# Two convolution layers in split fp16 products instead of fp32

## The edit

The second and fourth layers get a function of their own. Weights are scaled by a power of two found at run time and split into an fp16 high part and an fp16 rest; so is the normalized image: ScalarE writes `up_hi` in fp16 and the same values in fp32 as `exact`, and GpSimd writes `up_lo`, the difference, in fp16. TensorE sums high x high, low weight x high and high x low for each tap. The second form of the strip (`down_hi`, `down_lo`) is made by six fp16 copies on VectorE. The fp16 tiles have four buffers each. The constant part of the fourth layer is computed for four row groups only (first, two inner ones, last). The bias of the second layer is left out of its convolution and added in the Fourier layer's last add and in the group statistics. The semaphores of both layers are made once and count on.

```diff
-        group_scalars(nc, B, keep, 0, dram["x1"])
-        conv_phase(nc, B, t, keep, "l1", dram["x1"], dram["x2"], (t["w1"],), COL_B1)
-        group_scalars(nc, B, keep, 1, None)
+        group_scalars(nc, B, keep, 0, dram["x1"], None)
+        conv16_phase(nc, B, t, keep, "l1", dram["x1"], dram["x2"], (t["w1"],), None)
+        group_scalars(nc, B, keep, 1, None, COL_B1)
         fourier_phase(nc, B, t, keep, dram["x2"], dram["both"], dram["x3"])
-        group_scalars(nc, B, keep, 2, dram["x3"])
-        conv_phase(nc, B, t, keep, "l3", dram["x3"], dram["h"], (t["w3_p"], t["w3_d"]), COL_DWB)
+        group_scalars(nc, B, keep, 2, dram["x3"], None)
+        conv16_phase(nc, B, t, keep, "l3", dram["x3"], dram["h"], (t["w3_p"], t["w3_d"]), COL_DWB)
...
+def conv16_phase(nc, B, t, keep, tag, src, dst, weights, bias_col):
...
+        raw = [sb(f"raw{k}", [P, GS + 2, W]) for k in range(LB)]
+        exact = [sb(f"exact{k}", [P, GS + 1, W]) for k in range(2)]
+        up_hi = [sb(f"up_hi{k}", [P, (GS + 1) * PW], FP16) for k in range(LB)]
+        up_lo = [sb(f"up_lo{k}", [P, (GS + 1) * PW], FP16) for k in range(LB)]
+        down_hi = [sb(f"down_hi{k}", [P, GS * PW], FP16) for k in range(LB)]
+        down_lo = [sb(f"down_lo{k}", [P, GS * PW], FP16) for k in range(LB)]
+        res = [sb(f"res{k}", [P, GS * W]) for k in range(2)]
...
+        @block.sync
+        def _(sp):
+            sp.dma_start(wt[:, :, :, :], weights[0]).then_inc(w_in, 16)
+            sp.dma_start(eye[:, :], t["eye"]).then_inc(w_in, 16)
+            if fused:
+                sp.dma_start(factor[:, :, :, :], weights[1]).then_inc(w_in, 16)
+                sp.dma_start(ind[:, :, :], t["ind"]).then_inc(w_in, 16)
+                sp.dma_start(ind_w[:, :], t["ind_p"]).then_inc(w_in, 16)
+                sp.dma_start(ind_f[:, :], t["ind_d"]).then_inc(w_in, 16)
...
+            for k in range(LB):
+                load(0, k * GS, k)
+            per = STRIPS // LB
+            with sp.Fori(0, BODIES - 1) as m:
+                b, g0 = sp.snap(m // per), sp.snap(m % per * (LB * GS))
+                next_b, next_g0 = sp.snap((m + 1) // per), sp.snap((m + 1) % per * (LB * GS))
+                for k in range(LB):
+                    sp.wait_ge(res_ready[k % 2], (2 * m + (2 * M0 + k // 2 + 1)) * NT + 1)
+                    store(b, g0 + k * GS, k % 2)
+                    load(next_b, next_g0 + k * GS, k)
+            for k in range(LB):
+                sp.wait_ge(res_ready[k % 2], (2 * (M0 + BODIES - 1) + k // 2 + 1) * NT + 1)
+                store(B - 1, (STRIPS - LB + k) * GS, k % 2)
...
+        @block.scalar
+        def _(act):
+            act.wait_ge(w_ready, was_ready + 1)
+            with act.Fori(0, BODIES) as m:
+                b = act.snap(m // (STRIPS // LB))
+                for k in range(LB):
+                    n = m * LB + k
+                    act.wait_ge(loaded[k], (m + (M0 + 1)) * 16)
+                    act.wait_ge(strip_done, n + (N0 + 1))
+                    act.wait_ge(lo_done, n + (N0 + 1))
+                    act.sem_inc(act_passed, 1)
+                    for out in (inside(up_hi[k][:, :]), exact[k % 2][:, :, :]):
+                        for first, last, off in ((0, 3 * C, 1), (3 * C, P, 0)):
+                            ins = nc.scalar.activation(out[first:last, :, :], raw[k][first:last, off:off + GS + 1, :],
+                                                       ACT.Identity, bias=n_bias[first:last, bass.ds(b, 1)],
+                                                       scale=n_scale[first:last, bass.ds(b, 1)])
+                        ins.then_inc(up_done, 1)
+        @block.gpsimd
+        def _(pool):
+            with pool.Fori(0, BODIES) as m:
+                for k in range(LB):
+                    n = m * LB + k
+                    pool.wait_ge(up_done, n * 2 + (N0 * 2 + 2))
+                    pool.sem_inc(pool_passed, 1)
+                    nc.gpsimd.tensor_tensor(inside(up_lo[k][:, :]), exact[k % 2][:, :, :], inside(up_hi[k][:, :]),
+                                            ALU.subtract).then_inc(lo_done, 1)
...
+            pe.wait_ge(w_ready, was_ready + 1)
+            with pe.Fori(0, BODIES) as m:
+                for k in range(LB):
+                    n, h, u = m * LB + k, k % 2, m * 2 + k // 2
+                    pe.wait_ge(pad_ready, n + (N0 + 1))
+                    pe.wait_ge(res_ready[h], u * NT + (M0 * 2 * NT + 1))
+                    for j in range(NT):
+                        for kx in range(3):
+                            for wts, tiles in ((w_hi, (up_hi, down_hi)), (w_lo, (up_hi, down_hi)), (w_hi, (up_lo, down_lo))):
+                                for half in range(2):
+                                    rows = tiles[half][k][:, 2 * j * PW:(2 * j + 2) * PW].rearrange("p (g w) -> p g w", w=PW)
+                                    ins = nc.tensor.matmul(ps[half * HALF:(half + 1) * HALF, h, j, :],
+                                                           wts[:, half, kx, :], rows[:, :, kx:kx + W],
+                                                           start=(kx == 0 and wts is w_hi and tiles[0] is up_hi),
+                                                           stop=(kx == 2 and tiles[0] is up_lo))
+                        ins.then_inc(tile_done[h], 1)
+        @block.vector
+        def _(dve):
+            link = Chain(dve, setup, was_set)
+            for k in range(LB):
+                for tile in (up_hi, up_lo):
+                    link(nc.vector.memset(tile[k][:, :], 0.0))
+            link(nc.vector.memset(ones[:, :], 1.0))
+            dve.wait_ge(w_in, WEIGHTS_IN)
+            flat = wt[:, :, :, :].rearrange("p a k m -> p (a k m)")
+            if fused:
+                link(nc.vector.tensor_tensor(wt[:, :, :, :], wt[:, :, :, :], factor[:, :, :, :], ALU.mult))
+            link(nc.vector.tensor_reduce(size[:, 0:1], flat, axis=AX.X, op=ALU.max))
+            link(nc.vector.tensor_reduce(size[:, 1:2], flat, axis=AX.X, op=ALU.min))
+            link(nc.vector.tensor_scalar(size[:, 1:2], size[:, 1:2], -1.0, 1e-30, ALU.mult, ALU.max))
+            link(nc.vector.tensor_tensor(size[:, 0:1], size[:, 0:1], size[:, 1:2], ALU.max))
+            dve.sem_inc(to_pe, 1)
+            dve.wait_ge(from_pe, was_asked + 1)
+            link(nc.vector.tensor_reduce(size[0:1, 1:2], ps[0:1, 0, 0, 0:P], axis=AX.X, op=ALU.max))
+            link(nc.vector.tensor_scalar(size[0:1, 2:3].bitcast(U32), size[0:1, 1:2].bitcast(U32), 0x7F800000, None,
+                                         ALU.bitwise_and))
+            link(nc.vector.reciprocal(size[0:1, 3:4], size[0:1, 2:3]))
+            dve.sem_inc(to_pe, 1)
+            dve.wait_ge(from_pe, was_asked + 2)
+            link(nc.vector.tensor_scalar(size[:, 4:5], ps[:, 0, 1, 0:1], 1.0 / (UP * UP), None, ALU.mult))
+            link(nc.vector.tensor_scalar(size[:, 5:6], ps[:, 0, 1, 1:2], UP, None, ALU.mult))
+            link(nc.vector.tensor_scalar(flat, flat, size[:, 5:6], None, ALU.mult))
+            link(nc.vector.tensor_copy(w_hi[:, :, :, :], wt[:, :, :, :]))
+            link(nc.vector.tensor_tensor(w_lo[:, :, :, :], wt[:, :, :, :], w_hi[:, :, :, :], ALU.subtract))
...
+            def below(n, k):
+                dve.wait_ge(up_done, n * 2 + (N0 * 2 + 1))
+                nc.vector.tensor_copy(down_hi[k][:, :], up_hi[k][:, 0:GS * PW]).then_inc(whole_done, 1)
+                dve.wait_ge(lo_done, n + (N0 + 3))
+                nc.vector.tensor_copy(down_lo[k][:, :], up_lo[k][:, 0:GS * PW]).then_inc(whole_done, 1)
+                dve.wait_ge(whole_done, n * 2 + (N0 * 2 + 2))
+                for part in (slice(0, C), slice(3 * C, P)):
+                    nc.vector.tensor_copy(down_hi[k][part, :], up_hi[k][part, PW:(GS + 1) * PW])
+                    ins = nc.vector.tensor_copy(down_lo[k][part, :], up_lo[k][part, PW:(GS + 1) * PW])
+                ins.then_inc(pad_ready, 1)
+            def finish(n, u, k, m):
+                h = k % 2
+                dve.wait_ge(stored[h], (u + 2 * M0) * 16 + 1)
+                odd = m % (STRIPS // LB)
+                for j in range(NT):
+                    dve.wait_ge(tile_done[h], (u + 2 * M0) * NT + (j + 2))
+                    if j == NT - 1:
+                        dve.sem_inc(strip_done, 1)
+                    o = res[h][:, j * 512:(j + 1) * 512]
+                    if fused:
+                        at = odd if (k == 0 and j == 0) else odd + 1 if (k == LB - 1 and j == NT - 1) else 1
+                        add = inner[:, bass.ds(at, 2), :].rearrange("p g w -> p (g w)")
+                    else:
+                        add = raw[k][:, 1 + 2 * j:3 + 2 * j, :].rearrange("p g w -> p (g w)")
+                    nc.vector.scalar_tensor_tensor(o, ps[:, h, j, :], size[:, 4:5], add, ALU.mult, ALU.add) \
+                        .then_inc(res_ready[h], 1)
+                dve.wait_ge(res_ready[h], (u + (2 * M0 + 1)) * NT + 1)
+                for j in range(NT):
```

(151 more changed lines are left out.)

## The program it belongs to

```python
def reference(x, ...):                       # x: (16, 32, 256, 256) fp32
    x = x + _L0_conv_ref(_gn(x), ...)        # norm over 4 x 4 tiles, prelu, 3x3 conv in each tile
    x = x + _L1_conv_ref(_gn(x), W, b)       # 3x3 conv, 32 -> 32 channels, plus bias
    x = x + _L2_conv_ref(_gn(x), alpha, w)   # 2-D fractional Fourier transform, magnitude and angle, 1x1 conv
    x = x + _L3_conv_ref(_gn(x), ...)        # 1x1 conv, depthwise 3x3 conv (h), batch norm, gelu, offsets,
    return x                                 # bilinear sampling of _gn(x)

def _gn(v, G=16, eps=1e-5):                  # mean and variance of each image over pairs of channels
    ...
    return ((g - m) / jnp.sqrt(s + eps)).reshape(v.shape)
```

## Where the time went without the edit

| what | us |
|---|---|
| time of the kernel, median | 11,314.47 |
| profiled execution, its own time | 11,317.22 |
| its span in the trace | 11,315.4 |
| TensorE busy | 9,733.2 (86%) |
| VectorE busy | 8,621.2 (76%) |
| ScalarE busy | 7,437.7 (66%) |
| GpSimd busy | 3,534.7 (31%) |
| matmuls of the three convolutions (all l_ps, L506) | 3,962.5 |
| VectorE's add behind them in l0 and l1 (L594), 1024 | 755.8, 748 ns each |
| VectorE's add behind them in l3 (L591), 512 | 354.2, 692 ns each |
| VectorE's statistics (L600), 1536 | 949.5, 681 ns each |
| making `inner`: VectorE (L571), 8 | 18.2, 2,342 ns each |

### Profiler output for the unedited kernel

One profiled execution on the slowest core, in us unless ns is written; L12 is line 12 of the kernel. 1 busy time (PEld: TensorE's weight loads), 2 busy tenths in 40 slices (PEclk: granted clock), 3 DMA queues, 4 the chain that ended last, 5 costly groups with the idle time before them and its releaser, 6 DMA issues. The chain is left out here.

```text
span 11315.4 us, 128383 instructions
## 1 busy us (share of the span) xinstructions
PE 9733.2 (86%) x41051; PEld 3702.5 (33%) x41052; DVE 8621.2 (76%) x9340; ACT 7437.7 (66%) x5134; POOL 3534.7 (31%) x1156
## 2 busy tenths in 40 slices
PE   0499998999969999999999999995899995666665
PEld 0133332333324444444444444441233332222222
DVE  9777775555557888888888888885555559999999
ACT  0477776787837777777777777772678774454544
POOL 0377771000012222222222222220000007777777
PEclk9999999999989999999999999997999998888888
DMA  9566665666623666666666666667666658777776
GB/s 376 219 227 231 226 231 198 228 230 229 224 65 104 209 210 211 211 210 209 208 208 208 208 209 210 210 210 237 223 228 230 229 211 287 272 273 272 273 275 227
DMA packets 776454, 2532.40 MB, mean 224 GB/s; under 512 B 62048, under 2 KB 464608, under 8 KB 595808
## 3 DMA queue, kind: packets, MB, share of 16 engines
q1 hardware_dynamic: 776416, 2531.95, 65.1%
HBM read 1583.79 MB, written 947.91 MB: 224 GB/s over the span
## 5 line engine op out<-in xcount | busy, mean ns | idle before, releaser
L506 PE MATMUL l_ps<-l_pad,l_wt 128*64 128x512 f32 x18432 | 3962.5, 593 | 73.1 <-POOL l_pad L407 37.8
L468 ACT ACTIVATE l_pad<-l_raw,bias,scale 32x2048 f32<-32x2048 f32 (+2 forms) x1024 | 2115.5, 2090 | 586.6 <-PE l_ps L506 280.0
L1035 PE MATMUL ft_psb<-ft_col_m,ft_zh 128*128 128x512 f16 x8192 | 2436.7, 379 | 0.0
L506 PEld LDWEIGHTS l_ps<-l_pad,l_wt 128*64 128x64 f32 x18432 | 1306.3, 136 | 2727.3 <-issue 2727.3
L781 PE MATMUL sp_ps<-sp_h,sp_woff 128*128 128x512 f32 x2048 | 1203.2, 742 | 778.3 <-DVE sp_res L834 772.4
L1093 POOL CAST ft_xh<-ft_raw 128x2048 f16<-128x2048 f32 x128 | 241.9, 1890 | 4913.3 <-DVE ft_raw L1190 4913.3
L1035 PE MATMUL ft_psb<-ft_col_m,ft_zl 128*128 128x512 f16 x4096 | 1552.6, 379 | 0.0
L594 DVE SCALAR_TENSOR_TENSOR l_res<-l_ps,cols,l_raw 128x512 f32<-128x512 f32 x1024 | 755.8, 748 | 879.4 <-PE l_ps L506 861.3
L1024 PE MATMUL ft_psa<-ft_row_m,ft_xh 128*128 128x512 f16 x4096 | 1223.5, 380 | 81.9 <-POOL ft_xl L1095 42.5
L712 POOL TENSOR_TENSOR sp_dy<-sp_x 128x2048 f32<-128x2048 f32 x128 | 580.6, 4536 | 2091.6 <-DMA sp_x<-x_dram 1663.2
L1184 DVE SCALAR_TENSOR_TENSOR ft_zl<-ft_psa,ft_zh 128x1024 f16<-128x1024 f32 x512 | 624.1, 1219 | 703.3 <-ACT ft_zh L1105 703.3
(11 more groups left out here) (216 smaller groups left out, 12579.6 us busy)
## 6 DMA issues: line engine op xcount, KB each, us to landing
l_raw<-x_dram SPq DMA_DIRECT2D x256, 1280.0 KB, 7.2
x_dram<-l_res SPq DMA_DIRECT2D x256, 1024.0 KB, 4.7
ft_pair<-both_dram SPq DMA_DIRECT2D x256, 1024.0 KB, 7.8
l_raw<-in_xr SPq DMA_DIRECT2D x128, 1280.0 KB, 7.2
xs_raw<-in_xr SPq DMA_DIRECT2D x128, 1024.0 KB, 4.8
ft_raw<-x_dram SPq DMA_DIRECT2D x512, 256.0 KB, 8.4
both_dram<-ft_mg SPq DMA_DIRECT2D x512, 256.0 KB, 7.1
both_dram<-ft_an SPq DMA_DIRECT2D x512, 256.0 KB, 3.4
```

The source lines that it names most:

```text
L468: return nc.scalar.activation(pad[h][first:last, half, :, 1:W + 1], raw[k][first:last, off:off + GS, :], ACT.Identity, bias=keep["bias"][f ...
L506: ins = nc.tensor.matmul(ps[half * HALF:(half + 1) * HALF, h, j, :], wt[:, half, kx, :], window(pad[h], half, j, kx), start=(kx == 0), sto ...
L1035: ins = nc.tensor.matmul(ps_b[:, i % 2, pc, :], z[i][:, wc, im * W + pc * P:im * W + (pc + 1) * P], col_m[:, half, wc, 1 - im:3 - im, :].r ...
```

## Timing with the edit

The edit saved 1.1% of the run time.

The changed kernel took 11,190.07 us (median of 4 runs, 11,188.02 to 11,192.62) against 11,314.51 us beside it: a ratio of 0.9891, 95% interval [0.9874, 0.9908], 124 us less. The prediction said 76 us more.

The account below looks back on a forecast made before the run. With TensorE relieved, ScalarE, GpSimd and VectorE were to bound a strip, colliding at 10.5 us: +59 us over 256 strips, plus about 25 for setup and filling, 11,314 + 84, rounded to 11,390 us; range 11,160 to 11,900.

Parts of the forecast that it names:

- setup and filling: Start of the two changed layers: longer setup and filling, less the shorter constant part, add about 25 us.
- TensorE's new time: Changed layers: a strip's 72 fp16 matmuls take 7.7 us instead of 10.27, so TensorE stops being the limit.
- the cheaper of two readings: VectorE's six fp16 copies a strip: 3.7 us if a copy goes by its bytes, against 7.4 at fp32 speed.
- hand-overs: VectorE in a strip: some 0.5 us on top of 9.3 us of work.
- The loop over the four load buffers: Adds, reissue, load, ScalarE, GpSimd and five copies close in 28.6 to 30.2 us for three strips, 9.5 to 10.1 each.
- the margin for collisions: Three engines with under 10% of slack collide: 10.5 us a strip, 0.23 more than before, +59 us over 256 strips.
- The exclusion of VectorE and GpSimd: VectorE's copies and GpSimd's subtraction exclude each other: 6.7 + 3.7 = 10.4 us a strip, about 11,375 us; chance 0.4.
- The prediction's own way to a faster kernel: Changed layers: GpSimd's cheap time holds, nothing collides, 9.6 us a strip, minus 172 plus 25, near 11,167 us.
- a cheap GpSimd time: GpSimd's subtraction of 2304 elements a strip takes 5.1 us, by its fp32 add, rather than 6.7.
- copies at fp32 speed: Costly tail: VectorE's fp16 copies run no faster than fp32 ones, 13.3 us a strip, near 12,100 us.

## Afterwards

### Why the prediction was wrong

The prediction said 11,390 us, 76 us more than before; the kernel took 11,190 us, 124 us less.

**The main cause of the outcome.** TensorE set the pace of the two layers with 10.27 us a strip. With three fp16 products it is busy for 8.2 us of a strip, and the pace passed to VectorE at 9.78 us. Over 256 strips that is 125 of the 140.5 us by which the strips got shorter; 17.3 us came back as longer setup and filling. Two runs show it from both sides. With only two of the three products the kernel took 11,186 us against 11,190, so TensorE is no longer waited for. With a fourth product, and GpSimd's subtraction ordered behind VectorE's copies, TensorE was busy for the whole window again at 10.38 us a strip and the kernel took 11,357 us, 43 us more than before the change: the gain was gone, and all else of the change was still there.

**TensorE's new time: right.** The prediction read from two durations that an fp16 matmul is half as long and that the two 64-column halves still run side by side: 7.7 us. The trace has 919.34 us busy for 112.5 strips, 8.17 us, at a granted clock of 0.98: half a microsecond more than said, and still well below the pace.

**ScalarE: right.** 9.3 us a strip was said, 9.25 came.

**VectorE: right, by the cheaper of two readings, and it is the term that set the pace.** The prediction said 9.3 us of work and some 0.5 of hand-overs; 9.41 and 0.37 came, together the 9.78. It had only an fp32 copy of 1.23 us and took half of it for fp16 if a copy goes by its bytes; no row of before showed that, so this part was a guess that came out. An fp16 copy of 2064 took 0.695 us alone and about 0.61 back to back, so six cost 3.8 us. Of the 9.41 us, 0.19 are waiting inside an instruction (below). The Trainium skill, "VectorE: DVE Perf Modes", section "The perf-mode tier table", gives 693 ns for a bf16 copy of 2048 elements; the trace agrees with 695 ns for 2064 in fp16.

**GpSimd: too dear.** The prediction gave 5.1 to 6.7 us for the subtraction, the higher number from a subtraction to fp16 in the Fourier layer that averaged 5.96 us for 2048 elements. Here 2304 elements took 4.41 us.

**The loop over the four load buffers: not what set the pace.** The prediction closed it at 28.6 to 30.2 us for three strips, 9.5 to 10.1 each. With GpSimd's measured 4.41 us the same terms give about 28 us, an estimate of 9.3 a strip, below VectorE's 9.78. With the added wait, shortening the loop by shorter loads or by less of ScalarE gave the same time (11,145 and 11,146 us), and VectorE's pause before its first copy, 0.085 us a strip in the changed kernel, is 0.086 in the second of these two.

**The step that failed: the margin for collisions.** The sum itself gave 9.5 to 10.1 us a strip, and the prediction then put 10.5 in its place, "with collisions among three engines": +59 us where the strips measured -140.5. The pace was 9.78. Collisions there were, of VectorE and GpSimd, but in this kernel they cost 0.19 us a strip. This term is nearly all of the miss of 200 us; setup and filling had been put at +25 and measured +17.3.

**The exclusion of VectorE and GpSimd: the mechanism is real, its price was wrong both ways.** The prediction gave a chance of 0.4 to VectorE's copies and GpSimd's subtraction never running at the same time, and priced it as their sum, 10.4 us a strip. The runs show that the price depends on when the subtraction starts. It holds up copies and the small instruction that moves the statistics (24 numbers of a partition, 0.18 us alone). The adds, which read PSUM, and the statistics are not held up: four adds take 2.73 us and four statistics 2.47 us beside it. The means of one add and one statistics instruction, 744 and 681 ns, are the same in the second layer with four products, where the subtraction runs beside the copies. Adds and statistics take 5.2 us together, so a subtraction of 4.41 us fits beside them if it starts at most 0.8 us after the adds. The timeline of the changed kernel shows that it nearly fits:

```profile
2408.95 2.73 DVE L864 SCALAR_TENSOR_TENSOR l_res<-l_ps,l_size,l_raw 128x512 f32<-128x512 f32 x4
2409.84 4.64 ACT L736 ACTIVATE l_up_hi<-l_raw,l_n_bias,l_n_scale 96x2304 f16<-96x2304 f32 x2
2409.95 4.41 POOL L748 TENSOR_TENSOR l_up_lo<-l_exact,l_up_hi 128x2304 f16<-128x2304 f32 x1 [4.91 <-ACT l_exact L736]
2411.71 2.47 DVE L868 BATCH_NORM_STATS2 l_sst<-l_res 128x6 f32<-128x512 f32 x4
...
2414.33 0.18 DVE L871 TENSOR_SCALAR l_all_stats<-l_sst 128x24 f32 x1
```

The subtraction starts 1.0 us after the adds and ends at 2414.36, where the small instruction begins. On average that instruction takes 0.37 us instead of 0.18, so the exclusion costs the changed kernel about 0.19 us a strip, 49 us in all. That is close to the difference between 9.78 us and the 9.57 us of the kernel that loads only 4 of 10 row groups and has the wait that keeps GpSimd's subtraction off the copies (11,145 us). Once the subtraction starts late, during the copies or just ahead of the small instruction, VectorE waits for nearly all of it: strips of 13.3 to 13.8 us. Two kernels with less work fell into this, one with the shorter loads in its second layer only (11,605 us; its fourth layer kept 9.6 us a strip), one with a quarter of ScalarE's work left out in both layers (12,058 us), and the one wait that orders the two engines brought them to 11,145 and 11,146 us. The kernel with four products and without that wait (11,778 us) had both states too: 13.75 us a strip in its second layer and 10.38 in its fourth. Why one layer slips and the other does not is open. That a layer that has slipped mostly stays there fits the loop, since the start of a subtraction follows the adds of four strips before at a fixed distance, but this was argued from the timelines and not tested by itself.

The Trainium skill, "SBUF — State Buffer", section "Who interferes with whom", says that the pair of ports that VectorE and GpSimd share is held for a whole instruction and that the one issued later is fully blocked. The traces agree: with four products a copy of 0.69 us lasted 4.88 us and ended only after GpSimd's subtraction.

**The other side.** The prediction's own way to a faster kernel, a cheap GpSimd time, no collisions and 9.6 us a strip, ended at 11,167 us, 23 us from the measured time. It was the better reading of the rows, and it was left for a margin that no row carried. It was not right in all: something does collide, and it came out cheap because the subtraction happens to start with the adds. In the other phase kernels that do less took 13.3 us a strip, a time that the prediction had only for copies at fp32 speed. That the changed kernel has the good phase is luck that no row of before showed.

### What to carry to other kernels

When an engine that was busy all the time is relieved, price the next one from its own rows and let the pace be that, unless a row shows the collision; a margin for collisions can turn the sign of a small gain. Where VectorE copies from SBUF to SBUF beside a GpSimd instruction of some us, the cost was here anywhere from nothing to nearly the whole GpSimd instruction, by its phase: place the GpSimd instruction beside adds from PSUM or statistics with a wait, and suspect it when a tiny VectorE instruction has a mean far above its usual time. Less work upstream can shift the phase and make such a kernel slower.

### What the runs showed of the hardware that was not expected

- An instruction of VectorE on 24 numbers of a partition, 0.18 us alone, lasted 4.43 us beside a GpSimd subtraction of 4.40 us. The profile counts the wait as VectorE's busy time: in the kernel that leaves out a quarter of ScalarE's work VectorE is busy for 98% of a window in which strips take 13.3 us instead of 9.78.
- In that kernel 912 us of 12,058 us hang on the order in which instructions of two engines were issued: with one wait more it took 11,146 us.
- The same function ran in both states within one execution: with the shorter loads 13.46 us a strip in the second layer and 9.6 in the fourth.
- GpSimd's subtraction to fp16 took 1.92 ns an element here (4,414 ns for 2304), and 2.9 ns in the Fourier layer (5,955 ns for 2048). Whether the latter holds waiting of the same kind was not tested.
- With two products instead of three TensorE was busy for 70% of the window instead of 83%, and the granted clock was 0.84 instead of 0.98; the time did not grow, since TensorE was not waited for.
